# Macaron block on one core: how the first attention head's tiles are written, held back and staged

## The edit

Batches 0 to 2 are written as before, except that the keys of batch 2 wait. Of batch 3, only the position queries of heads 0 and 1 (16 of 128 rows) and the content queries of head 0 are written at first, the former on SyncE's and ScalarE's queues. Head 0's keys no longer go through DRAM: eight transfers copy them from the halves straight into stage_k, six on GpSimd's queue and two on SyncE's. SyncE then issues four of head 0's eight query loads and one content load, GpSimd the other four. Only when the loads counted on SyncE's semaphore have landed does SyncE issue the remaining writes: two of keys of batch 2, three of queries, two of content and two of keys of batch 3. Head 1's query loads move from SyncE to GpSimd. The layout of qc and kc in DRAM changes so that each head's rows lie together. VectorE's wait for all writes moves from ahead of head 0 to ahead of head 1's first transpose, with the halves moved to the part of pT that head 1 uses. TensorE's waits are recounted; the products are not touched.

```diff
--- before.py
+++ after.py
@@ -50,7 +50,10 @@
 VW = S + S // NI
 V_GROUPS = 4 * B
 V_EARLY = 6
-LOADS_FIRST = 6
+LOADS_EVEN = 10
+LOADS_ODD = 8
+LOADS_POOL = 13
+EARLY = 2 * HP
 LOADS = 16
 
 
@@ -59,8 +62,8 @@
 
 
     qs_dram = nc.dram_tensor("qs_scratch", (D, 2, 3, B * S), F16, kind="Internal").ap()
-    qc_dram = nc.dram_tensor("qc_scratch", (D, 4, B * S), F16, kind="Internal").ap()
-    kc_dram = nc.dram_tensor("kc_scratch", (D, 4, B, S), F16, kind="Internal").ap()
+    qc_dram = nc.dram_tensor("qc_scratch", (H, B, 2, HP, 2, S), F16, kind="Internal").ap()
+    kc_dram = nc.dram_tensor("kc_scratch", (H, B, 2, HP, 2, S), F16, kind="Internal").ap()
     z_dram = nc.dram_tensor("z_scratch", (D, 2, 3, 2 * S), F16, kind="Internal").ap()
     at_dram = nc.dram_tensor("attn_scratch", (H, HP, 16, 128), F32, kind="Internal").ap()
 
@@ -115,7 +118,7 @@
         w2g = pTf[:, 2176:2688].rearrange("p (c n) -> p c n", c=HC)
         w2b = pTf[:, 2688:3200].rearrange("p (c n) -> p c n", c=HC)
         pf = pTf[:, 3584:4096]
-        half = pTf[:, 4096:8192].bitcast(F16).rearrange("p (a n) -> p a n", a=4)
+        half = pTf[:, 10240:14336].bitcast(F16).rearrange("p (a n) -> p a n", a=4)
         uh, ul, kh, kl = (half[:, n, :] for n in range(4))
 
         vl = pTf[:, 8192:8192 + B * VW // 2].bitcast(F16).rearrange("p (b n) -> p b n", b=B)
@@ -204,7 +207,10 @@
         k_out = sem("k_out")
         q_out = sem("q_out")
         staged = [sem("staged_even"), sem("staged_odd")]
-        staged_first = sem("staged_first")
+        q_first = sem("q_first")
+        u_first = sem("u_first")
+        staged_pool = sem("staged_pool")
+        staged_second = sem("staged_second")
         v_diag_ready = sem("v_diag_ready")
         v_diag_zero = sem("v_diag_zero")
         scores_ready = sem("scores_ready")
@@ -289,15 +295,21 @@
             return dst.rearrange("p (i g) -> p i g", i=NI), src.rearrange("p (g i) -> p i g", i=NI)
 
         def stage_content(eng, h, par, b, done):
-            c_rows = qc_dram.rearrange("(h p) t n -> h (p t) n", p=HP)[h]
+            rows32 = qc_dram.rearrange("h b a p d n -> h b (a p d) n")[h][b]
 
             dst = stage_c[32 * b:32 * b + 32, par, :].rearrange("r (j b m) -> r j b m", j=4, b=B)[:, :, b]
-            src = c_rows[:, b * S:(b + 1) * S].rearrange("r (j m) -> r j m", j=4)
-            eng.dma_start(dst, src).then_inc(done, 16)
+            eng.dma_start(dst, rows32.rearrange("r (j m) -> r j m", j=4)).then_inc(done, 16)
 
         def stage_keys(eng, h, par, done):
-            k_rows = kc_dram.rearrange("(h p) t b n -> h b (p t) n", p=HP)[h]
-            eng.dma_start(stage_k[:, par, :], k_rows).then_inc(done, 16)
+            eng.dma_start(stage_k[:, par, :], kc_dram.rearrange("h b a p d n -> h (b a p d) n")[h]).then_inc(done, 16)
+
+        def first_keys(eng, b, done):
+
+            c = slice(b * S, (b + 1) * S)
+            for a in range(2):
+                r = 32 * b + 16 * a
+                eng.dma_start(stage_k[r:r + 16, 0, :], rep_ap(half[0:HP, 2 + a, c], [(0, 2), (1, S)]))\
+                    .then_inc(done, 16)
 
         def stage_queries(eng, h, par, done, rows_i=range(NI)):
             q_rows = qs_dram.rearrange("(h p) t k n -> h (p t) k n", p=HP)[h]
@@ -308,6 +320,24 @@
                     "r k (b m) -> r (k b) m", b=B)[:, :, i * NG:(i + 1) * NG]
                 eng.dma_start(dst, src).then_inc(done, 16)
 
+        def write_queries(eng, b, kind, r, done):
+
+            rows = (rep_ap(vl[r, b, :], [(NG, 2), (1, S)]), rep_ap(vh[r, b, :], [(0, 2), (1, S)]),
+                    rep_ap(vh[r, b, NG:], [(0, 2), (1, S)]))[kind]
+            eng.dma_start(qs_dram[r, :, kind, b * S:(b + 1) * S], rows).then_inc(done, 16)
+
+        def write_content(eng, b, h0, h1, done):
+            c = slice(b * S, (b + 1) * S)
+            for a in range(2):
+                eng.dma_start(qc_dram[h0:h1, b, a].rearrange("h p d n -> h (p d n)"), half[HP * h0:HP * h1, 0:2, c])\
+                    .then_inc(done, 16)
+
+        def write_keys(eng, b):
+            c = slice(b * S, (b + 1) * S)
+            for a in range(2):
+                eng.dma_start(kc_dram[:, b, a].rearrange("h p d n -> h (p d n)"),
+                              rep_ap(half[:, 2 + a, c], [(0, 2), (1, S)])).then_inc(k_out, 16)
+
         def rep_ap(view, dims):
 
             return bass.AP(view.tensor, view.offset, [list(view.ap[0])] + [list(d) for d in dims])
@@ -337,37 +367,45 @@
             stage_pos(0, 0)
             stage_pos(1, 1)
 
-            for b in range(B):
-                c = slice(b * S, (b + 1) * S)
-
-                sp.wait_ge(q_split, 2 * b + 1)
-                sp.dma_start(qs_dram[:, :, 1, c], rep_ap(vh[:, b, :], [(0, 2), (1, S)])).then_inc(q_out, 16)
+            for b in range(B - 1):
+
+                sp.wait_ge(q_high, 2 * b + 1)
+                write_queries(sp, b, 1, slice(0, D), q_out)
+                sp.wait_ge(v_extended, 2 * b + 1)
+                write_queries(sp, b, 2, slice(0, D), q_out)
                 sp.wait_ge(v_extended, 2 * b + 2)
-                sp.dma_start(qs_dram[:, :, 0, c], rep_ap(vl[:, b, :], [(NG, 2), (1, S)])).then_inc(q_out, 16)
-                sp.dma_start(qs_dram[:, :, 2, c], rep_ap(vh[:, b, NG:], [(0, 2), (1, S)])).then_inc(q_out, 16)
-
+                write_queries(sp, b, 0, slice(0, D), q_out)
                 sp.wait_ge(q_split, 2 * b + 2)
-                for t, src in ((0, uh), (2, ul)):
-                    sp.dma_start(qc_dram[:, t:t + 2, c], rep_ap(src[:, c], [(0, 2), (1, S)]))\
-                        .then_inc(u_out[b], 16)
-                if b < B - 1:
+                write_content(sp, b, 0, H, u_out[b])
+                if b < B - 2:
                     sp.wait_ge(k_split, b + 1)
-                else:
-                    sp.wait_ge(k_split_last, 1)
-                for t in (0, 2):
-                    sp.dma_start(kc_dram[:, t:t + 2, b, :], rep_ap(kh[:, c], [(B * S, 2), (1, S)]))\
-                        .then_inc(k_out, 16)
-            sp.wait_ge(q_out, 16 * 3 * B)
+                    write_keys(sp, b)
+            sp.wait_ge(v_extended, 2 * B)
+            write_queries(sp, B - 1, 0, slice(0, EARLY), q_first)
+            sp.wait_ge(q_split, 2 * B)
+            write_content(sp, B - 1, 0, 1, u_first)
+            sp.wait_ge(k_split_last, 1)
+            first_keys(sp, B - 1, staged[0])
+            sp.wait_ge(q_out, 16 * 3 * (B - 1))
+            sp.wait_ge(q_first, 16 * 3)
             sp.wait_ge(stage_zero, 8)
-            stage_queries(sp, 0, 0, staged[0], range(NI - 2))
-            sp.wait_ge(k_out, 32 * B)
-            stage_keys(sp, 0, 0, staged[0])
+            stage_queries(sp, 0, 0, staged[0], range(4))
+            sp.wait_ge(u_first, 32)
+            stage_content(sp, 0, 0, B - 1, staged[0])
+
+            sp.wait_ge(staged[0], 16 * LOADS_EVEN)
+            sp.wait_ge(k_split, B - 1)
+            write_keys(sp, B - 2)
+            for kind in range(3):
+                write_queries(sp, B - 1, kind, slice(EARLY, D), q_out)
+            write_content(sp, B - 1, 1, H, u_out[B - 1])
+            write_keys(sp, B - 1)
 
             for b in range(B):
                 sp.wait_ge(u_out[b], 32)
                 stage_content(sp, 1, 1, b, staged[1])
+            sp.wait_ge(k_out, 32 * B)
             stage_keys(sp, 1, 1, staged[1])
-            stage_queries(sp, 1, 1, staged[1])
 
             def stage(h, par):
 
@@ -477,27 +515,30 @@
                     if n - 1 in QK_STEPS:
                         b = QK_STEPS[n - 1]
 
+                        pool.wait_ge(q_high, 2 * b + 1)
+                        nc.gpsimd.tensor_copy(vh[:, b, S:VW], vh[:, b, 1:NG + 1]).then_inc(v_extended, 1)
                         pool.wait_ge(q_split, 2 * b + 1)
                         nc.gpsimd.tensor_copy(vl[:, b, S:VW], vl[:, b, 1:NG + 1]).then_inc(v_extended, 1)
-                        nc.gpsimd.tensor_copy(vh[:, b, S:VW], vh[:, b, 1:NG + 1]).then_inc(v_extended, 1)
                         if b < B - 1:
                             c = slice(b * S, (b + 1) * S)
                             pool.wait_ge(k_high, 2 * b + 2)
                             nc.gpsimd.tensor_tensor(kl[:, c], k_full, kh[:, c], ALU.subtract).then_inc(k_split, 1)
+                        if b < B - 1:
+                            pool.wait_ge(k_split, b + 1)
+                            first_keys(pool, b, staged_pool)
                     if n in (22, 24, 26):
                         b = (22, 24, 26).index(n)
                         pool.wait_ge(u_out[b], 32)
-                        stage_content(pool, 0, 0, b, staged_first)
+                        stage_content(pool, 0, 0, b, staged_pool)
 
             ln_rstd(0, 0)
             ln_low(0, 0)
             ln_rstd(0, 1)
             ffn(0)
-            pool.wait_ge(q_out, 16 * 3 * B)
             pool.wait_ge(stage_zero, 8)
-            stage_queries(pool, 0, 0, staged_first, range(NI - 2, NI))
```

(38 more changed lines are left out.)

## The computation

```python
x = x + 0.5 * ffn(layernorm(x), ...)
x = x + attn(layernorm(x), Wq, bq, Wk, bk, Wv, bv, Wp, bp, Wo, bo, u, v)
x = x + 0.5 * ffn(layernorm(x), ...)

# attn
q, k, val = heads(x @ Wq + bq), heads(x @ Wk + bk), heads(x @ Wv + bv)
pos = (sinusoid(512, 128) @ Wp + bp).reshape(S, H, P).transpose(1, 0, 2)
content_score = einsum('bhsp,bhtp->bhst', q + u, k)
pos_score = relative_shift(einsum('bhsp,htp->bhst', q + v, pos))
weights = softmax((content_score + pos_score) / sqrt(P), axis=-1)
out = einsum('bhst,bhtp->bhsp', weights, val)
return out.transpose(0, 2, 1, 3).reshape(B, S, D) @ Wo + bo
```

## The kernel as it stood

| what | value |
|---|---|
| median of 3 runs | 447.42 us (446.59 to 447.7) |
| profiled execution, its own time | 447.46 us |
| its span in the trace | 445.3 us |
| VectorE busy | 398.2 us (89%) |
| TensorE busy | 357.0 us (80%) |
| VectorE's share of the chain that ended last | 58% |
| qs, qc and kc writes | 28 of 256 KB |

### Its profile

How to read it: one execution, slowest core, us unless ns; L and a number is a source line. 1 busy time by engine, 2 the same in 40 slices (tenths; PEclk the granted TensorE clock), 3 DMA queues, 4 the chain that set the end, 5 groups by cost and what they waited for, 6 DMA issues and landing times.

```text
span 445.3 us, 18049 instructions
## 1 busy us (share of the span) xinstructions
PE 357.0 (80%) x7328; PEld 288.1 (65%) x7328; DVE 398.2 (89%) x579; ACT 263.9 (59%) x650; POOL 113.4 (25%) x157
## 2 busy tenths in 40 slices
PE   1869898756979889898898987988989889676974
PEld 1647675645767767677676766776767767573664
DVE  8786988429999999999999999999999999948685
ACT  1666555316666666666666666666666666614980
POOL 7543745390020201202102022020120210025552
PEclk9988899969899999999999999999999999988898
DMA  7005147920322313213133132231321301500002
GB/s 213 1 1 186 51 148 245 296 62 12 81 57 43 81 26 87 68 31 84 40 65 75 19 88 56 44 80 20 88 64 30 89 7 25 75 18 2 0 26 71
DMA packets 60182, 30.67 MB, mean 69 GB/s; under 512 B 36880, under 2 KB 58928, under 8 KB 60016
## 3 DMA queue, kind: packets, MB, share of 16 engines
q1 hardware_dynamic: 59376, 29.22, 25.8%
q10 hardware_dynamic: 576, 0.73, 0.6%
q0 software_dynamic: 192, 0.18, 0.2%
HBM read 19.11 MB, written 11.01 MB: 68 GB/s over the span
## 4 chain that ended last, share of the span: by engine, by line
DVE 58%; issue 17%; PE 11%; ACT 5%; POOL 2%; SPq 2%; DMA 2%; DVEq 1%; POOLq 0%; ACTq 0%
DVE pT L894 30%; DVE negmax L886 19%; PE pair L1014 3%; ACT v_rep L602 2%; DVE xh L702 2%; ACT v_rep L590 1%; PE pair L969 1%; DVE v_rep L820 1%; DVE sqsum L814 1%; DMA qs_scratch<-pT 1%; SPq L309 1%; PE pair L1183 1%; DMA stage_k<-kc_scratch 1%; DVE stat L692 1%; PE pair L1116 1%
## 5 line engine op out<-in xcount | busy, mean ns | idle before, releaser
L633 ACT ACTIVATE probs<-pair,negmax 128x512 f32<-128x512 f32 x256 | 173.7, 683 | 111.3 <-DVE negmax L886 111.3
L886 DVE TENSOR_REDUCE negmax<-pair 128x2 f32<-128x1024 f32 x128 | 152.1, 1188 | 10.4 <-PE pair L1133 10.4
L894 DVE STREAM_TRANSPOSE pT<-probs 128x1024 f32<-128x1024 f32 x128 | 157.0, 1226 | 0.5 <-ACT probs L633 0.5
L1116 PE MATMUL pair<-stage_k,stage_c 128*32 128x512 f16 x1024 | 117.2, 408 | 47.4 <-ACT probs L633 40.8
L1122 PE MATMUL pair<-stage_z,stage_q 128*32 128x512 f16 x1024 | 111.4, 384 | 0.0
L1133 PE MATMUL pair<-stage_z,stage_q 128*32 128x438 f16 (+58 forms) x1024 | 102.9, 282 | 0.0
L508 POOL COPY v_diag<-v_rep 32x512 f32 (+1 forms) x64 | 38.9, 607 | 233.9 <-PE pair L1148 226.5
L1128 PE MATMUL pair<-stage_z,stage_q 128*32 128x16 f16 (+50 forms) x1024 | 97.9, 277 | 0.0
L1148 PE MATMUL pair<-pT,v_diag 128*32 128x128 f32 (+1 forms) x2176 | 93.3, 271 | 3.6 <-DVE pT L894 3.6
L1116 PEld LDWEIGHTS pair<-stage_k,stage_c 128*32 128x32 f16 x1024 | 50.7, 140 | 69.5 <-ACT probs L633 55.4
L1148 PEld LDWEIGHTS pair<-pT,v_diag 128*32 128x32 f32 x2176 | 73.3, 114 | 4.1 <-DVE pT L894 3.8
(11 more groups left out here) (112 smaller groups left out, 326.0 us busy)
## 6 DMA issues: line engine op xcount, KB each, us to landing
stage_z<-z_scratch SPq DMA_DIRECT2D x16, 254.0 KB
qs_scratch<-pT SPq DMA_DIRECT2D x12, 256.0 KB, 2.7
stage_q<-qs_scratch SPq DMA_DIRECT2D x126, 24.0 KB
stage_z<-z_scratch SPq DMA_DIRECT2D x16, 128.0 KB
qc_scratch<-pT SPq DMA_DIRECT2D x8, 256.0 KB, 3.5
kc_scratch<-pT SPq DMA_DIRECT2D x8, 256.0 KB, 3.5
stage_k<-kc_scratch SPq DMA_DIRECT2D x16, 128.0 KB
stage_z<-z_scratch SPq DMA_DIRECT2D x16, 127.5 KB
```

What stands on the lines that cost most here:

```text
L633: nc.scalar.activation(probs[:, q % 6, :], score_pair(q // 2)[:, q % 2, :], ACT.Exp, bias=negmax[:, q % 8:q % 8 + 1], accum_out=rowsum[:, ...
L886: nc.vector.tensor_reduce(negmax[:, 2 * n % 8:2 * n % 8 + 2], score_pair(n)[:, :, :], AX.X, ALU.max, negate=True).then_inc(max_ready, 1)
L894: nc.vector.transpose(pT[:, par, 2 * n:2 * n + 2, :].rearrange("p a s -> p (a s)"), probs[:, 2 * n % 6:2 * n % 6 + 2, :].rearrange("p a s ...
L1116: mm(bank[32 * j:32 * j + 32, :], all_rows[:, 32 * j:32 * j + 32], stage_k[:, par, :], start=True, stop=False, skip_group_check=True)
```

## Timing with the edit

Run time went down by 1.0%.

| | before | after |
|---|---|---|
| median of 6 runs | 447.0 us (445.24 to 449.27) | 442.11 us (439.23 to 444.61) |
| ratio to before, 95% interval | | 0.9896 [0.9857, 0.9936] |
| profiled execution, its span | 447.46 us, 445.3 us | 440.37 us, 438.2 us |
| start of VectorE's last update of x ahead of attention (three last tiles) | 66.28 us | 62.95 us |
| head 0's first product | 93.64 us | 86.66 us |

A forecast was written before the change was run, and what follows sets the result against it. Staging was taken to set head 0's start, VectorE's last piece bounding the gain at about 6 us. Loads at about 88.0 us, 5.6 us sooner than 93.64, less half a microsecond, gave 442.3 us, between 440.8 and 445.0.

The forecast's parts named there:

- The writes are held by bandwidth: Ahead of head 0's loads, the writes were taken as bandwidth-limited, engines moving 260 to 366 GB/s from 70 to 87 us.
- Five small transfers and five loads at 0.69 us each, from 78.5 us: SyncE's issues ahead of head 0, starting once the halves are extended, were to take 6.9 us, to 85.4 us.
- The landing: Head 0's loads were to need 2.6 us to land behind SyncE's issues, so be there at about 88.0 us.
- its half microsecond of loss: Half a microsecond taken off the gain for ScalarE's two issues ahead of its value copies and GpSimd's between its statistics.
- The bound by VectorE's last piece: VectorE's last piece ahead of head 0's first product ends at 87.56 us, said to bound the gain at about 6 us.
- Nothing is given back: At head 1, late writes were to land at about 97 us and loads by 101, before TensorE wants them.

## Afterwards

### Why the prediction was right, and which of its terms were not

It forecast 442.3 us, and 442.11 was measured (ratio to before 0.9896, interval 0.9857 to 0.9936). The direction and the place were right: head 0's first product starts sooner, and all that follows keeps its length (351.7 us before, 351.5 after). That the number agrees to 0.2 us is luck, since one of its terms was 2.7 us off.

**The main cause.** Two limits stood side by side ahead of head 0's loads, and the change lifts both: the serial issues of SyncE's queue, and the 2.2 MB of whole writes of the last batches which the loads had to let pass. In the kernel before they ended 0.8 us apart: the last key write landed at 89.0 us, and SyncE's queue came to the load of the keys at 89.84 (87.2 and 88.20 in a second trace). From VectorE's last update of x to head 0's first product the kernel took 27.4 and 28.1 us in two traces before, and 23.7 after. With the change kept but everything issued by SyncE again the stretch was 27.0 us and the kernel took 446.31 us, 0.9976 of before. With the work spread over the queues in the kernel before, and the writes left whole and the keys in DRAM, it was 28.1 us and 445.31 us, again 0.9976. Neither part alone shows a gain whose interval is clear of 1; together they bring 3.65 to 4.4 us of the stretch. The new layout in DRAM and VectorE's later wait stand in the kernel with everything on SyncE too, so they bring no more by themselves than its 0.4 to 1.1 us. Of the bytes' side, whole query and content writes cost 1.6 us of the stretch when put back alone, the key route through DRAM 1.2; each of these is a single trace, and the times (443.23 and 443.17 us) are not clear of the change's.

**"The writes are held by bandwidth."** Half right. With the work spread over the queues and the writes left whole, SyncE had two writes fewer to issue and still issued its last one 19.0 us behind the update, as before, because others took longer; it then waited for the last key write, 5.27 us in flight. So the bytes set the end there, and it seems that they hold the queue as well; that was not tried by itself. But with small writes, all on SyncE's queue, the engines moved at most 113 GB/s (in slices of 0.4 us) from 80.4 us to the last load, and head 0 still started nearly as late as before; that is issue.

**Five small transfers and five loads at 0.69 us each, from 78.5 us.** The price of an issue was about right: ten took 7.28 us (77.81 to 85.09) where 6.9 were forecast. The start was mis-sized. The forecast let SyncE begin as soon as GpSimd had extended the queries' halves, 12.2 us behind the update of x (78.5 less 66.28). In the trace it began 14.9 us behind (77.81 less 62.95), since the five query and content writes of batch 2 still held it, from 71.76 us on; the last two of them took 2.89 us. The landing gave 1.2 us back: 1.43 us from the end of the last issue to 86.52, where 2.6 were put. Half of that is a slip in the sum, which added at the end of an issue a time that is counted from its start; from its start the last load took 2.04 us. The stretch came out at 23.7 us instead of the 22.2 that the sum with its half microsecond of loss implied. The traces thus show 3.65 to 4.4 us of a gain that the medians put at 4.9. That the time still agreed lies within its scatter: the interval of the ratio, times 447.0, allows a gain of 2.9 to 6.4 us.

**The bound by VectorE's last piece.** What else head 0 needs is VectorE's last piece of work ahead of it, and the forecast put the loads 0.4 us behind that; they landed 2.5 us behind (86.52 against 84.03). There is still room. The piece ended 21.1 us behind the update, and 21.3 before: the half microsecond taken off for the issues on ScalarE's and GpSimd's queues does not show there.

**"Nothing is given back."** Right: head 1's first product waits 3.02 us for ScalarE's probabilities, and for no load. The nine late writes took 7.4 us to issue (86.54 to 93.93), where 6.2 were put, and the last landed at 97.3, where 97 was put.

**Holding back the big writes.** The late writes stand behind head 0's loads in the order of issue, and a wait for these loads to land adds nothing that shows: with the wait dropped the kernel took 441.02 us, 0.9881 of before (0.9831 to 0.9932), which overlaps the change's own ratio.

**The traces' 7.1 us.** Another 3.3 us of the difference between the two profiled runs stood there before the stretch began. A second trace of the kernel before had that point at 64.34 us instead of 66.28, and the changed kernel and its variants had it between 62.95 and 64.34. It goes with the clock granted to TensorE ahead of it: traces of either kernel with the same clock (as 1.00, 0.89 and 0.93 of full speed from 15 to 30, 30 to 45 and 45 to 58 us) have that point at the same time, to 0.2 us.

The Trainium skill, page "DMA: Bandwidth & Descriptors", section "Issuing engines are not separate DMA queues", says that starting transfers from several engines saves only the issuing sequencer's time, usually small beside the transfer. The first half agrees with these runs: spreading the issues alone moved nothing while the transfers were the limit. The second does not hold for loads of 24 to 32 KB: with everything issued by SyncE, eight took it 5.17 us to issue one after another, and the last load held it for 0.60 of the 2.13 us until it landed.

### What to carry to other kernels

When the chain shows a string of issues and a transfer's landing side by side, price the two apart: how long the queue needs if every transfer were instant, and when the last byte lands if issues were free. If the two ends stand close, as at 89.0 and 89.84 us here, relieving one alone only exposes the other, and both have to be cut in one change. Start the sum when the issuing queue is free, not when the data is ready; and put late work behind urgent work in the order of issue before adding a wait for it.

### What was not expected of the hardware

The time that a transfer's issue holds its queue is not a constant. Batch 2's two content writes, the same bytes each time, held SyncE for 2.89 us in the trace after, where ScalarE issued its two query writes beside them (the second from 75.51 to 76.09 us), for 2.38 to 2.62 in three variants that kept ScalarE's writes (batch 3's writes whole, no wait, keys through DRAM), and for 1.50 with those writes moved to SyncE. That looks like a price of the second queue, but over all five of batch 2's query and content writes it does not stand: 6.0 us in the trace after, 4.7 to 5.8 in the three variants, and 4.6 with the writes moved. Most issues took about 0.6 us, and now and then one took 1.5 to 2; with everything on SyncE that fell even on a write of 32 KB (1.54 us). In the kernel before, with its other layout in DRAM, two whole writes on ScalarE's queue left the content writes at 2.00 us, against 1.87 and 1.95 without, but batch 2's two key writes took 2.22, against 1.09 and 1.04. These are single traces; whether the second queue, the bytes in flight or the layout lengthens the issues was not tried.
